# A message-passing layer: the node rows of the edges picked by matrix products instead of an indirect gather

**Profile.** How to read it: one execution, slowest core, us unless ns; L and a number is a source line. 1 busy time by engine, 2 the same in 40 slices (tenths; PEclk the granted TensorE clock), 3 DMA queues, 4 the chain that set the end, 5 groups by cost and what they waited for, 6 DMA issues and landing times.

```text
span 3020.5 us, 45046 instructions
## 1 busy us (share of the span) xinstructions
PE 2189.1 (72%) x11486; PEld 1751.2 (58%) x11486; DVE 1706.8 (57%) x4601; ACT 1602.0 (53%) x2624; POOL 2246.3 (74%) x1619
## 2 busy tenths in 40 slices
PE   5976787777777777777777777877777777787345
PEld 4665565565556556556655655655665565566334
DVE  5655555556556555555655655555565565556387
ACT  4755565555555555555555655655555555555111
POOL 0287787877787887887877887778877778878744
PEclk9987888888888888888888888888888888888667
DMA  7866556555555555555555555565565565555465
GB/s 249 237 105 122 107 106 125 110 103 123 110 105 122 111 105 121 110 111 117 111 115 112 108 120 113 105 125 110 103 124 109 104 122 111 107 121 97 68 183 164
DMA packets 239018, 364.77 MB, mean 121 GB/s; under 512 B 63664, under 2 KB 165712, under 8 KB 238992
## 3 DMA queue, kind: packets, MB, share of 16 engines
q0 software_dynamic: 153504, 218.99, 42.4%
q1 hardware_dynamic: 80560, 125.26, 14.0%
q10 hardware_dynamic: 4928, 20.22, 1.8%
HBM read 234.68 MB, written 129.64 MB: 121 GB/s over the span
## 4 chain that ended last, share of the span: by engine, by line
issue 43%; POOL 30%; DMA 17%; DVE 3%; POOLq 1%; PE 0%; ACT 0%; ACTq 0%; DVEq 0%; SPq 0%
POOL work L454 17%; DMA agg<-work,target 17%; POOL agg L474 13%; DVE own L1012 1%; POOLq L299 1%; DVE st L823 0%; DVE yy L845 0%; DMA work<-agg 0%; DVE work L1003 0%; DVE yy L847 0%; POOLq L498 0%; POOLq L463 0%; POOLq L487 0%; PE z3a L692 0%; DVE newton L849 0%
## 5 line engine op out<-in xcount | busy, mean ns | idle before, releaser
L474 POOL DMA_INDIRECT agg<-work,target x784 | 1332.7, 1700 | 339.1 <-issue 249.2
L454 POOL DMA_INDIRECT work<-hn_tab,dst_c x784 | 842.7, 1075 | 301.9 <-issue 227.1
L759 PE MATMUL z3a<-a_p,f_p 128*128 128x512 f32 x1176 | 466.1, 547 | 314.0 <-DVE a_p L942 301.9
L600 ACT ACTIVATE stage<-z2a,b_sb 128x512 f32<-128x512 f32 x196 | 134.9, 688 | 961.6 <-DVE a_p L942 860.9
L929 DVE TENSOR_TENSOR target<-is_dup,src_c 128x8 int32<-128x8 f32 x98 | 16.4, 167 | 1061.3 <-DMA agg<-work,target 1061.3
L759 PEld LDWEIGHTS z3a<-a_p,f_p 128*128 128x128 f32 x1176 | 284.8, 254 | 493.3 <-issue 438.6
L942 DVE TENSOR_TENSOR a_p<-stage,a_p 128x512 fp32r<-128x512 f32 x784 | 504.9, 687 | 41.8 <-issue 19.9
L711 PE MATMUL z<-work,w_sb 128*128 128x512 f32 x196 | 155.7, 887 | 368.0 <-DVE work L911 368.0
L776 PE MATMUL wa<-f_p,a_p 128*128 128x256 f32 x2352 | 352.9, 296 | 0.0
L776 PE MATMUL wb<-f_p,a_p 128*128 128x256 f32 x2352 | 351.6, 295 | 0.0
L759 PE MATMUL z3b<-a_p,f_p 128*128 128x512 f32 x1176 | 349.9, 439 | 0.0
(11 more groups left out here) (138 smaller groups left out, 3465.1 us busy)
## 6 DMA issues: line engine op xcount, KB each, us to landing
src_r<-src_rows SPq DMA_DIRECT2D x98, 512.0 KB, 4.8
work<-dist SPq DMA_DIRECT2D x196, 128.0 KB
work<-env_d SPq DMA_DIRECT2D x196, 128.0 KB
work<-hn_tab,dst_c POOLq DMA_INDIRECT x784, 2.9
agg<-work,target POOLq DMA_INDIRECT x784
x_sb<-x SPq DMA_DIRECT2D x10, 640.0 KB, 7.0
agg<-own SPq DMA_DIRECT2D x10, 640.0 KB, 4.6
agg<-own POOLq DMA_DIRECT2D x10, 640.0 KB, 8.7
```

The source lines that it names most:

```text
L454: pool.indirect_dma_start(out=hn_g[q][j // 2][:, (j % 2) * HID:(j % 2 + 1) * HID], out_offset=None, in_=hn_tab, in_offset=bass.IndirectOff ...
L474: pool.indirect_dma_start(out=agg[i], out_offset=bass.IndirectOffsetOnAxis(ap=target[q][:, j:j + 1], axis=0), in_=summed[q][j // 2][:, (j ...
L600: act.activation(a2[m], z2[m][:], ACT.Silu, bias=b23_sb[:, m:m + 1])
L759: i = nc.tensor.matmul(z3[m][:], f2_p[wi][:, kk, m * P:(m + 1) * P], a2_p[c1][ai][:, kk, :], start=kk + term == 0, stop=kk + term == 3)
```

**Timings so far.**

| what | value |
|---|---|
| time, median of 3 runs | 3019.06 us (3016.07 to 3021.1) |
| span of the profiled execution (its own time, from its first to its last instruction) | 3020.5 us |
| busy: GpSimd, TensorE | 2246.3 us (74%), 2189.1 us (72%) |
| busy: VectorE, ScalarE | 1706.8 us (57%), 1602.0 us (53%) |
| chain of work that ended last | issue 43%, GpSimd 30%, DMA 17%, VectorE 3% |
| DMA queue of GpSimd | 218.99 MB in 153504 packets, 42.4% of 16 engines' span |
| granted TensorE clock, mean | 0.834 |

**Computes.**

```python
dst = minimum((6250 * uniform((100000,)) ** 2.0).astype(int32), 49999)
_o = argsort(dst, stable=True);  src = src[_o];  dst = dst[_o]
...
rbf = exp(-0.5 * ((d[:, None] - centers) / (abs(widths) + EPS_W)) ** 2)
r = rbf * env[:, None]
r = silu(r @ rbf_w1 + rbf_b1) @ rbf_w2 + rbf_b2
W = silu(r @ filt_w1 + filt_b1)
W = silu(W @ filt_w2 + filt_b2) @ filt_w3 + filt_b3
row, col = src, dst
msg = (x[col] @ node_w + node_b) * W
agg = segment_sum(msg, row, num_segments=6250)
```

**Patch.** For each chunk, a window of 128 consecutive rows of the table is loaded, beginning at the `dst` of the chunk's first edge. VectorE makes a 0/1 matrix (`hits`) and TensorE multiplies it with the window (`pick_rows`), in two parts (high and low) that a second table `hl_tab` holds. ScalarE copies the product to the buffer that the gather used to fill alone (`take_rows`). The index of an edge whose row lies in the window is raised by 8192, past the table, and the gather has a bound; so it moves only the rows of edges outside the window (`misses`). The gather stays at its place in GpSimd's program and now waits for `take_rows` of its own pair of tiles (`hg_ready`); before, it waited for the messages of two superchunks earlier (`msg_ready`). The sums of equal targets lose their second PSUM bank, which the picked rows now share with layer 1.

```diff
+        hl_tab = nc.dram_tensor("hl_tab", [N_PAD, 2 * HID], F32).ap()
+        miss_d = nc.dram_tensor("miss_d", [P, E_COLS], I32).ap()
...
-        cps = [ps("cps"), z1]
+        cps = ps("cps")
...
+            def window(c, b):
+
+                first = sp.value_load(first_v[c:c + 1, :] if isinstance(c, int) else first_v[bass.ds(c, 1), :],
+                                      min_val=0, max_val=N_NODES - 1)
+                wait_past(sp, g_ready, c * 2 - 2)
+                sp.dma_start(hnw[b][:].bitcast(F32), hl_tab[bass.ds(first, P), :]).then_inc(win_in[b], 16)
...
             def two(n, more=True):
 
+                src_of(n * 2, 0)
+                dstr_of(n * 2, 0)
                 dst_of(n * 2, n, 0)
                 if more:
                     for q in range(2):
                         distances(n * 2 + 2 + q, q)
-                src_of(n * 2, 0)
+                src_of(n * 2 + 1, 1)
+                dstr_of(n * 2 + 1, 1)
+                window(n * 4, 0)
                 dst_of(n * 2 + 1, n, 1)
-                src_of(n * 2 + 1, 1)
-
+                for k in range(1, 4):
+                    window(n * 4 + k, k % 2)
...
                     in_offset=bass.IndirectOffsetOnAxis(ap=dst_c[q][:, j:j + 1], axis=0),
+                    bounds_check=N_PAD - 1, oob_is_err=False,
                 ).then_inc(gath[q][j // 2], 16)
...
                         if j % 2 == 0:
-                            wait_past(pool, msg_ready, s * 4 - 8 + j // 2 + 1)
+                            wait_past(pool, hg_ready, s * 4 + j // 2 + 1)
...
+                def take_rows(pair):
+
+                    if exists(t - 1):
+                        act.wait_ge(g_ready, (t - 1) * 2 + pair + 1)
+                        wait_past(act, msg_ready, (t - 1) * 2 + pair - 7)
+                        act.activation(hn_g[((k + 3) // 2) % 2][((k + 1) % 2) * 2 + pair], z1[:], ACT.Copy).then_inc(hg_ready, 1)
...
                 for pair in range(2):
+                    take_rows(pair)
                     take_sums(pair)
...
-                    wait_past(pe, sum_ready, c * 2 - 1 + pair)
-                    if pair == 1 and k % 2 == 1 and exists(n * 2 + (k + 1) // 2, N_SUPER):
-                        pe.wait_ge(a1_ready, n * 2 + (k + 1) // 2 + 1)
+                    wait_past(pe, sum_ready, c * 2 + pair)
...
+                def pick_rows(pair):
+
+                    if not exists(t - 1):
+                        return
+                    b = (k + 1) % 2
+                    if pair == 0:
+                        pe.wait_ge(hit_ready, t)
+                        pe.wait_ge(win_in[b], 16 * (n * 2 + (k + 1) // 2) if b == 0 else 16 * (n * 2 + k // 2))
+                        if k % 2 == 1 and exists(n * 2 + (k + 1) // 2, N_SUPER):
+                            pe.wait_ge(a1_ready, n * 2 + (k + 1) // 2 + 1)
+                    wait_past(pe, hg_ready, (t - 1) * 2 + pair)
+                    for i2 in range(2):
+                        tile = pair * 2 + i2
+                        for term in range(2):
+                            i = nc.tensor.matmul(z1[:, i2 * HID:(i2 + 1) * HID], hit[b][:, tile * P:(tile + 1) * P],
+                                                 hnw[b][:, term * HID:(term + 1) * HID], start=term == 0, stop=term == 1)
+                    i.then_inc(g_ready, 1)
+
                 for pair in range(2):
+                    pick_rows(pair)
                     add_equal(pair)
...
+            def split(g, n, slot):
+
+                ve.wait_ge(hn_ready, (g + 1) * 3)
+                ve.wait_ge(hl_free[slot], 16 * (n + 1))
+                V.tensor_copy(hl[slot][:, :, 0, :], og[slot]).then_inc(hl_hi, 1)
+                ve.wait_ge(hl_hi, g + 1)
+                V.tensor_tensor(hl[slot][:, :, 1, :], og[slot], hl[slot][:, :, 0, :].bitcast(F32), ALU.subtract).then_inc(hl_ready, 1)
+
+            def misses():
...
+                V.tensor_scalar(rel, rel, 0.5 * P, float(FAR), ALU.is_lt, ALU.mult).then_inc(miss_step, 1)
+                ve.wait_ge(miss_step, 3)
+                V.tensor_tensor(dcol, dcol, rel, ALU.add).then_inc(miss_step, 1)
...
+            def hits(c, n, k):
+
+                q = k // 2
+                h = k % 2
+                if h == 0:
+                    ve.wait_ge(dstr_in[q], 16 * (n + 1))
+                wait_past(ve, g_ready, c * 2 - 2)
+                to = dst_r[q][:, h * CHUNK:(h + 1) * CHUNK]
+                V.tensor_scalar(hit[h][:], to, to[:, 0:1], part_no[:], ALU.subtract, ALU.is_equal).then_inc(hit_ready, 1)
+
...
+                if exists(t):
+                    hits(t, n, k)
                 if exists(t - 1):
                     rest(t - 1, k + 1, a3_ready, a3, a3_p, w_ready, lo3_ready)
```

More of the change, by code:

```diff
@@ L66 @@
 ROUND = 1.5 * 2.0 ** 23
+FAR = 8192
 F32 = mybir.dt.float32
@@ L74, with build @@
 AX_X = mybir.AxisListType.X
-def build(nc, x, src_cols, src_rows, dst_cols, dist, centers, widths, w1, b1, w2t, b2, f1, fb1,
+def build(nc, x, src_cols, src_rows, dst_cols, dst_rows, dst_first, dist, centers, widths, w1, b1, w2t, b2, f1, fb1,
           f2, fb2, f3, fb3, node_w, node_b, ln_g, ln_b, gate_w, gate_b, out):
@@ L164, in build @@
         zeros = groups(own, SLOTS, 1)[0]
+        dcol = work[:, N_ROWS + 9 * HID:N_ROWS + 9 * HID + E_COLS].bitcast(I32)
+        rel = work[:, N_ROWS + 9 * HID + E_COLS:N_ROWS + 9 * HID + 2 * E_COLS]
+        first_bc = work[:, N_ROWS + 9 * HID + 2 * E_COLS:N_ROWS + 9 * HID + 2 * E_COLS + N_CHUNK].bitcast(I32)
+        dst_r = [x_sb[:, i * SUPER:(i + 1) * SUPER].bitcast(I32) for i in range(2)]
         bias_rows = work[0:96, N_ROWS:N_ROWS + 9 * HID].rearrange("p (k b n) -> p k b n", k=3, b=3)
@@ L193, in build, with part_of @@
         a2_p = [[sb(f"a2_p{i}{j}", [P, 2, CHUNK], F32R) for j in range(2)] for i in range(2)]
-        a3_p = [[sb(f"a3_p{i}{j}", [P, 2, CHUNK], F32R) for j in range(2)] for i in range(2)]
-        msg_p = [[[sb(f"msg_p{i}{j}{k}", [P, 2 * HID], F32R) for k in range(2)] for j in range(2)] for i in range(2)]
+        parts = sb("parts", [P, 8 * 2 * CHUNK], F32R)
+        def part_of(i):
+            return parts[:, i * 2 * CHUNK:(i + 1) * 2 * CHUNK]
+        a3_p = [[part_of(2 * i + j).rearrange("p (k n) -> p k n", k=2) for j in range(2)] for i in range(2)]
+        msg_p = [[[part_of(4 + 2 * i + j)[:, k * CHUNK:(k + 1) * CHUNK] for k in range(2)] for j in range(2)] for i in range(2)]
+        hl = [parts[:, i * 2 * G_LEN:(i + 1) * 2 * G_LEN].rearrange("p (t k h) -> p t k h", t=G_T, k=2) for i in range(SLOTS)]
+        hit = [sb(f"hit{i}", [P, CHUNK], F32R) for i in range(2)]
+        hnw = [sb(f"hnw{i}", [P, 2 * HID], F32R) for i in range(2)]
+        part_no = sb("part_no", [P, 1], I32)
         z1 = ps("z1")
@@ L276, in build @@
         sum_ready = sem("sum_ready")
+        first_in = sem("first_in")
+        miss_step = sem("miss_step")
+        miss_out = sem("miss_out")
+        hl_ready = sem("hl_ready")
+        hl_hi = sem("hl_hi")
+        hl_free = [sem(f"hl_free{i}") for i in range(SLOTS)]
+        dstr_in = [sem("dstr_in0"), sem("dstr_in1")]
+        win_in = [sem("win_in0"), sem("win_in1")]
+        hit_ready = sem("hit_ready")
+        g_ready = sem("g_ready")
+        hg_ready = sem("hg_ready")
         N_WTS = 15
@@ L288, in build @@
         srow_v = src_rows.rearrange("(s a e) -> s a e", a=1, e=SUPER)
+        drow_v = dst_rows.rearrange("(s a e) -> s a e", a=1, e=SUPER)
+        hl_v = hl_tab.rearrange("(g p t) (k h) -> g p t k h", p=P, t=G_T, k=2)
+        first_v = dst_first.rearrange("(c a) -> c a", a=1)
+        miss_v = miss_d.rearrange("p (s j) -> s p j", j=8)
         def row(v, n=P):
@@ L339, in dst_of @@
                     wait_past(sp, gath[q][j], 32 * n)
-                sp.dma_start(dst_c[q][:], dst_cols[s]).then_inc(dst_in[q], 16)
+                sp.dma_start(dst_c[q][:], miss_v[s]).then_inc(dst_in[q], 16)
             def src_of(s, q):
@@ L345, in src_of, with dstr_of @@
                 sp.dma_start(src_c[q][:], src_cols[s]).then_inc(src_in[q], 16)
+            def dstr_of(s, q):
+                wait_past(sp, hit_ready, s * 2 - 2)
+                sp.dma_start(dst_r[q], drow_v[s].to_broadcast([P, SUPER])).then_inc(dstr_in[q], 16)
+            def window(c, b):
[3 more added lines that the diff above has]
+                sp.dma_start(hnw[b][:].bitcast(F32), hl_tab[bass.ds(first, P), :]).then_inc(win_in[b], 16)
             def weights():
@@ L375, in nodes @@
                     sp.dma_start(dist_c, dist.rearrange("(p c) -> p c", p=P)).then_inc(dist_in, 16)
+                    sp.dma_start(dcol, dst_cols).then_inc(first_in, 16)
+                    sp.dma_start(first_bc, row(dst_first)).then_inc(first_in, 16)
                 if isinstance(g, int) and g == 2:
@@ L378, in nodes @@
                 if isinstance(g, int) and g == N_GROUPS - 1:
+                    sp.wait_ge(miss_step, 4)
+                    sp.dma_start(miss_d, dcol).then_inc(miss_out, 16)
                     for q in range(2):
```

(67 more changed lines are left out.)

**Predicted.** GpSimd's issuing was taken to bound the edge loop: 28 - 1 + 12 = 39 us per superchunk, 98 of them 3820 us, with 270 us outside about 4090 us. Forecast 4080 us, 8 times in 10 between 3680 and 4350.

**After the run.** The kernel now needs 40.6% more time.

The changed kernel takes 4242.8 us (median of 4 runs, 4239.5 to 4248.8); the kernel before takes 3020.1 us in the same comparison (3016.1 to 3023.3). The ratio is 1.406, 95% interval 1.403 to 1.408: slower, by 1223 us. The profiled execution's span is 4237.8 us, its mean granted TensorE clock 0.790.

What follows compares the result with a forecast made beforehand.

Steps and rivals of the forecast that it cites:

- That GpSimd bounded the loop, and that the gathers stay in its program: Edge loop: GpSimd spends nearly all of about 28 us per superchunk issuing; all 784 gathers stay in its program.
- 0.15 us less: GpSimd's gather: with nearly every index past the bound, it costs perhaps 0.15 us less than its 1.05.
- The length of the idle time: GpSimd before the first gather of a superchunk: idle about 12 us, with exponentials in ScalarE's way every second superchunk.
- the twelve matmuls of the second layer: TensorE's second layer, within GpSimd's idle time before the gather: about 4.2 us per superchunk.
- the landing: Last scatter of superchunk s-2, awaited before the targets of s are written: lands in about 3 us, an estimate.
- the pick's 0.6 us: Four pick matmuls on TensorE, counted within GpSimd's idle time before the gather: 0.6 us per superchunk.
- GpSimd's own part: GpSimd's time per superchunk without the new idle time: 28 us less 1 for cheaper gathers.
- 39 summed: Edge loop: a superchunk takes 28 - 1 + 12 = 39 us, 98 of them 3820 us.
- ahead of the loop: Outside the loop: 270 us, gaining a little for the second table.
- the 4090 of the sum: Whole kernel: 3820 us for 98 superchunks with 270 us outside the loop, about 4090 us.
- That the added matmuls and copies fit beside GpSimd's work: TensorE and ScalarE in the loop: the added matmuls and copies fit into the longer period of a superchunk.
- The strongest rival: GpSimd's loop: skipping gathers 0.3 us with gap, restart 8 us, superchunk 27 us, kernel 2930 us; chance of faster 0.06.

**Why the prediction was right.**

It forecast 4080 us, within 3680 to 4350, and slower; measured were 4242.8.

**The main cause.** GpSimd's gather was made to wait for rows of its own chunk, and those rows stand behind GpSimd's own scatters. The picked rows of chunk 2s+2 need VectorE's step 2s+2; that comes in VectorE's program behind the write of the targets of superchunk s, which waits until the last scatter of superchunk s-2 has landed; and GpSimd issues that scatter directly before the gather that wants those rows. So once in each superchunk GpSimd stands idle while the scatter lands and VectorE, TensorE and ScalarE run one after another: 14.1 us of the 40 us that a superchunk takes, where it took 28. That this is the cause was shown from both sides. The kernel before with one wait added and nothing else, so that a gather also waits for one of ScalarE's second-layer activations of its own chunk, took 3843.3 us, 822 of the 1223 us more; the changed kernel with all its added work, but with the gather's old wait and every row gathered, took 3109.2 us; and the changed kernel with the targets written one step later, which opens the ring and leaves the gather waiting for the picked rows, took 3181.3 us. The other 401 us come on top once the ring is there. In the change the rest of the second layer, the exponentials of every second turn and the copy stand in it too: against the kernel with only the wait added, GpSimd is idle for 14.1 us in a turn instead of 10.5 and a superchunk takes 40.0 us instead of 36.3, which is 363 us for 98 of them; and the first gather starts 33 us later (at 152.5 us, not 119.0).

**That GpSimd bounded the loop, and that the gathers stay in its program.** Right. The prediction took the gather to cost 0.15 us less when it skips its rows; it costs no less: 1.09 us on average against 1.075, and 1.05 us where it runs undisturbed against 0.99 in the kernel before. The kernel with the gather's old wait, whose gathers have the bound too but move every row, shows the same 1.05 us; so skipping saved nothing, and the 0.06 us came with the bound or another part of the change. The bytes of GpSimd's queue fell from 218.99 to 116.99 MB, by 102.0 of the 102.8 MB that 784 gathers of 128 rows of 1 KB hold; so nearly all rows were skipped. What the change wanted to save was GpSimd's time, and the time is in making the instruction, not in moving rows. The Trainium skill, page "Perfetto Trace Analysis", section "DMA Instruction — SWDGE (GPSIMD)", says that the profiled end of such an instruction is the end of descriptor generation and not of the data's movement; the trace agrees, as the time from issue to landing did fall, from 2.9 to 2.2 us, and the instruction's time did not.

**The length of the idle time.** This is the term that was too small: about 12 us were predicted for a superchunk, 14.1 were measured. Turns with the exponentials in them (15.3 us of idle time before the gather at 2053 us) alternate with turns without (13.2 us, at 2011 us), and both were longer than their terms added up to.

The prediction put the twelve matmuls of the second layer at 4.2 us, from an average of the loop. In the turn with the exponentials, at 2042 us, they took 5.5; in a chunk shortly before it (2015 us), with TensorE at work since 2003 us, they took 3.1. Two windows of the kernel after, with the granted clock (PEclk):

```profile
core 0: us, PE busy (x) PEld busy (x) DVE busy (x) ACT busy (x) POOL busy (x), PEclk, DMA share, GB/s
2015.50:2018.70 3.20, 3.20 (x16) 2.60 (x16) 3.17 (x19) 3.20 (x7) 2.59 (x3) 1.00 0.25 34
2042.30:2047.80 5.50, 5.48 (x12) 3.78 (x12) 5.43 (x11) 4.04 (x7) 0.00 (x0) 0.50 0.75 202
```

Behind the stall of 15 us the clock granted is 0.50, the lower level of 1.2 GHz; in the stretch without a stall before them it is 1.00. So in that turn the stall lengthened itself by 2.4 us against the higher level, and by 1.3 us against the 4.2 that were summed. The Trainium skill, page "TensorE: Matmul & The Clock Gate", section "Part 1: The HAM clock gate (the "warmup" mystery)", gives 1.2 GHz as the clock of a TensorE that has been idle; these two rows agree with it.

In the turn without the exponentials something else stands ahead of the second layer, which the sum left out: VectorE's products for the next superchunks (L1039) and TensorE's product with `rbf_w1` (L794), which ran at a granted clock of 0.50 (2002.90 to 2004.97 us).

```profile
2002.08 1.29 DVE L1039 TENSOR_TENSOR work<-work 128x512 f32<-128x512 f32 x2
...
2002.90 2.07 PE L794 MATMUL z<-work,w_sb 128*128 128x512 f32 x2 [17.23 <-DVE work L1039]
...
2011.47 1.27 POOL L520 DMA_INDIRECT work<-hn_tab,dst_c  x1 [13.24 <-ACT work L692]
```

Left out in both kinds were 0.9 us from the end of the copy to the start of the gather. Two terms were too large: the landing, put at 3 us by an estimate that rests on no row, took 2.3 to 2.4 us from the end of the scatter's issue to the write of the targets; and the pick's 0.6 us passed beside ScalarE's work on the second layer and lengthened nothing. That these errors partly cancelled was luck.

**GpSimd's own part.** Predicted 28 - 1 = 27 us for a superchunk, measured 26.1, for another reason than the one given: not cheaper gathers, but scatters of 1.60 us instead of 1.72 and shorter gaps. Both kernels with the stall show such scatters (1.63 us in the one with the added wait alone), and where the stall is gone they are dearer again (1.669 us with the later targets); why is not shown. With this and the longer idle time a superchunk took 40.0 us against 39 summed, 98 us for all of them. Another 43 us were lost ahead of the loop, for which the sum had next to nothing. Together these are 141 of the 153 us between the 4090 of the sum and the 4242.8 measured.

**That the added matmuls and copies fit beside GpSimd's work.** Right as far as the engines' time goes: with the gather's old wait all of it costs 88 us (3109.2 against 3021.2), where the change lost 1223. Where it stands in the ring it does lengthen the turn, as said.

**The strongest rival,** by which the kernel would have become faster with gathers of 0.3 us and a restart of 8 us, needed the skipped gather to be almost free. The trace shows that it is not, and the restart took 14.1 us.

**What to carry to other kernels.**

Before an instruction in a busy engine's program is given a later input, follow the input back: if it depends, through any in-order engine, on that same engine's previous instruction, the engine's queue becomes a ring and its full latency is paid in every turn, however little each engine has to do. Look for the place where the ring passes through a wait that isn't needed yet; here the move of a 0.17 us write by one step gave back 1063 us. And an indirect transfer whose cost is its issuing was not made cheaper here by skipping what it moves: to relieve GpSimd, instructions would have to be taken out (this follows from the trace; it was not tried).

**What the runs showed of the hardware.**

GpSimd's queue made exactly as many packets with nearly all rows skipped as with all of them moved: 153504 before and after, while its bytes fell by 47%. Its line of the page after (packets, MB, share of 16 engines' span), and that of the gather's issues (median us from issue to landing, 2.9 before):

```profile
q0 software_dynamic: 153504, 116.99, 24.3%
...
work<-hn_tab,dst_c POOLq DMA_INDIRECT x784, 2.2
```

24.3% of 4237.8 us are 1030 us of the engines' time, where it was 42.4% of 3020.5 us, that is 1281 us: less by 20% only, for 47% fewer bytes. The packets recorded in the traces show what became of the skipped rows: of this queue's packets of 4096 bytes there are 25152 before and 152 after, and 25000 packets of 16 bytes have come in their place; the kernel with the gather's old wait, which has the bound but moves every row, has 25152 and none. All gathers together, 784 times 128 rows of 1 KB, would fill 25088 packets of 4096 bytes. On average such a packet took 210 ns before, and one of 16 bytes takes 11 ns. The queue's 100352 packets of 1024 bytes, as many as the scatters have rows, stayed; they are 871 of the 1281 us before and 930 of the 1030 after. So by these counts the engines' time fell little because the scatters' part had been the larger one.
